# Turning the normalised rows by DMA transposes in the second half of a fused attention and FFN kernel

### What is the reference?

```python
x = x + xattn0(layernorm(x), ctx, ctx)
x = x + ffn0(layernorm(x), ...)
x = x + xattn1(layernorm(x), ctx)
x = x + L1_ffn(layernorm(x), W, b, A, B, gate_w, gate_b)

def L1_ffn(h, W, b, A, B, gate_w, gate_b):      # ranks 8, 16, 32, 64
    out = h @ W.T + b
    probs = softmax(h @ gate_w.T + gate_b)
    weight, selected = top_k(probs, 1)
    lora = stack([h @ A[:r].T @ B[:, :r].T for r in RANKS])
    return out + lora[selected] * (weight / weight)
```

### What was edited?

The scaled and shifted rows are written twice by ScalarE: as float16 (`ln_high`) and as float32 (`ln`). VectorE subtracts the first from the second to give `ln_low`, at the place in its order where it subtracted before. SyncE turns each half by one DMA transpose per tile into `lnT`. The transposes of the next tile stand in SyncE's order between the load of x and the store of this tile's output; SyncE's loop over tiles is written out. TensorE's transposes of `ln`, and the reads of their banks, are gone.

```diff
+    ln_half = [sb("ln_high", [P, D], F16), sb("ln_low", [P, D], F16)]
...
+    turned = [counted("high_turned", [("lnT", 16, 1)]), counted("low_turned", [("lnT", 16, 1)])]
+    half_ready = [counted("ln_high_ready", [("ln", 1, 1)]), counted("ln_low_ready", [("ln", 1, 1)])]
...
 # SyncE, in the slot of a tile, after the load of x
+                if here(slot, 1):
+                    if here(slot, -1):
+                        wbank.wait_filled(sp, "main", slot.back(1), NQ - 1)
+                    if slot.n == 0:
+                        sp.wait_ge(up_low, 2)
+                    for h in range(2):
+                        sp.wait_ge(half_ready[h].sem, half_ready[h].after("ln", slot))
+                        sp.dma_start_transpose(lnT[:, (slot.n + 1) % 2, h, :, :], ln_half[h][:]
+                                               ).then_inc(turned[h].sem, 16)
                 if here(slot, 0):
                     wbank.wait_read(sp, "main", slot, NQ - 1)
                     sp.dma_start(out[...], xt[:, slot.n % 4, :])
...
 # ScalarE
+                    act.wait_ge(rstd_ready.sem, rstd_ready.after("ln", slot))
                     if slot.n >= 0:
-                        tbank.wait_filled(act, "lnT", slot.back(1), 3)
-                    act.wait_ge(rstd_ready.sem, rstd_ready.after("ln", slot))
+                        act.wait_ge(turned[0].sem, turned[0].after("lnT", slot.back(1)))
+                        act.wait_ge(half_ready[1].sem, half_ready[1].after("ln", slot.back(1)))
+                    nc.scalar.activation(ln_half[0][:], xt[:, (slot.n + 1) % 4, :], ACT.Identity, scale=rstd[:],
+                                         bias=shift[:]).then_inc(half_ready[0].sem, 1)
                     nc.scalar.activation(ln[:], xt[:, (slot.n + 1) % 4, :], ACT.Identity, scale=rstd[:], bias=shift[:]
                                          ).then_inc(ln_ready.sem, 1)
...
-                    for k in range(4):
-                        tbank.wait_filled(act, "lnT", slot, k)
-                        b = tbank.bank("lnT", slot, k)
-                        nc.scalar.activation(lnT[high half, 4 blocks], b[:], ACT.Copy).then_inc(high_ready.sem, 1)
...
 # VectorE, after the third eviction of the main product
-                    for k in range(4):
-                        dve.wait_ge(high_ready.sem, high_ready.after("lnT", slot, k + 1))
-                        nc.vector.tensor_tensor(two[1], tbank.bank("lnT", slot, k)[:], two[0], ALU.subtract)
+                    dve.wait_ge(ln_ready.sem, ln_ready.after("ln", slot))
+                    if slot.n >= 0:
+                        dve.wait_ge(turned[1].sem, turned[1].after("lnT", slot.back(1)))
+                    nc.vector.tensor_tensor(ln_half[1][:], ln[:], ln_half[0][:], ALU.subtract
+                                            ).then_inc(half_ready[1].sem, 1)
...
 # TensorE
                 if here(slot, 0):
-                    tbank.wait_read(pe, "lnT", slot.back(1), 3)
+                    for h in range(2):
+                        pe.wait_ge(turned[h].sem, turned[h].after("lnT", slot.back(1)))
...
-                if here(slot, 1):
-                    pe.wait_ge(ln_ready.sem, ln_ready.after("ln", slot))
-                    for k in range(4):
-                        b = tbank.take(pe, "lnT", slot, k)
-                        for m in range(4):
-                            c = 4 * k + m
-                            last = nc.tensor.transpose(b[:, m * P:(m + 1) * P], ln[:, c * P:(c + 1) * P], ident[:])
-                        last.then_inc(tbank.filled.sem, 1)
```

More of the change, by code:

```diff
@@ L1074, in counted @@
         return Counted(sem(name), stages, tiles, per_round, first)
-    T_STAGES = [("hmT", 1, 0), ("lnT", 4, 1)]
+    T_STAGES = [("hmT", 1, 0)]
     W_STAGES = [("down", 1, 0), ("main", 4, 0)]
@@ L1079, in pass_b @@
     wbank = Banks(nc, ctx, "bw", counted("bw_filled", W_STAGES))
-    high_ready = counted("high_ready", [("hmT", 1, 0), ("lnT", 4, 1)])
+    high_ready = counted("high_ready", [("hmT", 1, 0)])
+    turned = [counted("high_turned", [("lnT", 16, 1)]), counted("low_turned", [("lnT", 16, 1)])]
+    half_ready = [counted("ln_high_ready", [("ln", 1, 1)]), counted("ln_low_ready", [("ln", 1, 1)])]
     steps = counted("bsteps", [("gate", 12, 0), ("ln", NQ, 1)])
@@ L1139, in stages @@
                     j = (slot.n + 2) % 4
-                    if slot.n == 0 and not slot.rounds:
+                    if slot.n == 0:
                         sp.wait_ge(ag_low, 1)
-                    if slot.n == 1 and not slot.rounds:
+                    if slot.n == 1:
                         sp.wait_ge(up_low, 1)
                     if here(slot, -2):
-                        sp.wait_ge(x_stored[j], 16 * ((slot.n + 2) // 4 + slot.rounds))
+                        sp.wait_ge(x_stored[j], 16 * ((slot.n + 2) // 4))
                     sp.dma_start(xt[:, j, :], x3[bass.ds(tile(slot, 2) * P, P), :]).then_inc(x_loaded[j], 16)
+                if here(slot, 1):
+                    if here(slot, -1):
+                        wbank.wait_filled(sp, "main", slot.back(1), NQ - 1)
+                    if slot.n == 0:
+                        sp.wait_ge(up_low, 2)
[3 more added lines that the diff above has]
+                                               ).then_inc(turned[h].sem, 16)
                 if here(slot, 0):
@@ L1151, in stages @@
                                  ).then_inc(x_stored[slot.n % 4], 16)
-            schedule(sp, stages)
+            for s in range(first, tiles):
+                stages(Slot(s))
             for j in range(4):
@@ L1220, in stages @@
                     nc.scalar.activation(hmT2[0:MAXR, :], b[0:MAXR, 0:P], ACT.Copy).then_inc(high_ready.sem, 1)
-                if here(slot, 1):
[L1222 to L1225, removed]
-                    for k in range(4):
-                        tbank.wait_filled(act, "lnT", slot, k)
-                        b = tbank.bank("lnT", slot, k)
-                        nc.scalar.activation(
-                            lnT[:, (slot.n + 1) % 2, 0, 4 * k:4 * k + 4, :].rearrange("p a b -> p (a b)"), b[:], ACT.Copy
-                        ).then_inc(high_ready.sem, 1)
+                if once:
+                    split_w(2)
+                    split_w(3)
             schedule(act, stages)
@@ L1433 @@
     }
-    nc = bacc.Bacc("TRN2", target_bir_lowering=False, num_devices=1)
+    nc = bacc.Bacc("TRN2", target_bir_lowering=False, num_devices=1, dynamic_dma_scratch_size=1024)
     aps = {n: nc.dram_tensor(n, a.shape, F32, kind="ExternalInput").ap() for n, a in arrays.items()}
```

### What did one profiled run look like?

The page is one execution under the profiler, slowest core; times in us unless marked ns, Lnnn a source line. Parts: engine busy times, 40 slices in busy tenths (PEclk is TensorE's granted clock), DMA queues, the critical chain, the costliest instruction groups (busy, mean ns, idle before and its releaser), DMA issues. The chain is left out here.

```text
span 3064.8 us, 45759 instructions
## 1 busy us (share of the span) xinstructions
PE 2877.8 (94%) x17600; PEld 1676.2 (55%) x17600; DVE 1586.2 (52%) x3444; ACT 972.4 (32%) x1541; POOL 159.2 (5%) x619
## 2 busy tenths in 40 slices
PE   3889899998989999899869999999999999999999
PEld 2666566566666566566434544545445445445444
DVE  5787878788787878878563222222222222222221
ACT  4554536365464545534351001011011010110110
POOL 0000000000000000000000000000000000000000
PEclk7999999999999999999979999999999999999999
DMA  7224234152422425124161111011011011011010
GB/s 277 75 97 173 83 112 171 70 206 76 164 112 87 170 96 206 49 97 165 55 213 56 42 42 55 28 56 56 28 56 56 28 56 56 28 56 49 35 42 28
DMA packets 58782, 276.35 MB, mean 90 GB/s; under 512 B 4611, under 2 KB 4611, under 8 KB 33539
## 3 DMA queue, kind: packets, MB, share of 16 engines
q1 hardware_dynamic: 58566, 273.33, 24.0%
HBM read 206.20 MB, written 67.11 MB: 89 GB/s over the span
## 5 line engine op out<-in xcount | busy, mean ns | idle before, releaser
L185 PE MATMUL bw_bank<-wt,lnT 128*128 128x512 f16 x4608 | 1013.1, 380 | 1.7 <-DVE wt L172 1.6
L185 PEld LDWEIGHTS bw_bank<-wt,lnT 128*128 128x128 f16 x4608 | 451.2, 98 | 536.7 <-DVE wt L172 3.7
L1246 DVE SCALAR_TENSOR_TENSOR xt<-bw_bank,unscale,xt 128x512 f32<-128x512 f32 x128 | 93.2, 749 | 895.1 <-PE bw_bank L1359 895.1
L185 PE MATMUL w_bank<-ctxN,probT 128*128 128x512 f16 x1536 | 339.0, 381 | 3.3 <-DVE xt L652 1.9
L185 PE MATMUL bw_bank<-w,lnT 128*128 128x512 f16 x1536 | 337.3, 379 | 0.0
L1229 ACT ACTIVATE lnT<-bt_bank 128x512 f16<-128x512 f32 x128 | 66.5, 603 | 662.5 <-PE bt_bank L1388 662.5
L185 PEld LDWEIGHTS w_bank<-ctxN,probT 128*128 128x128 f16 x1536 | 149.5, 98 | 200.0 <-DVE xt L652 15.6
L185 PEld LDWEIGHTS bw_bank<-w,lnT 128*128 128x128 f16 x1536 | 148.3, 98 | 174.1 <-issue 0.8
L185 PE MATMUL t_bank<-ctxT,ln3T 128*128 128x512 f16 x768 | 170.7, 379 | 4.7 <-DVE expT L642 2.8
L185 PE MATMUL t_bank<-w,ln3T 128*128 128x512 f16 x768 | 171.0, 379 | 4.0 <-DVE expT L642 4.0
L652 DVE TENSOR_TENSOR xt<-w_bank,xt 128x512 f32<-128x512 f32 x256 | 158.9, 682 | 2.7 <-PE w_bank L912 2.4
(11 more groups left out here) (160 smaller groups left out, 3373.4 us busy)
## 6 DMA issues: line engine op xcount, KB each, us to landing
xt<-x SPq DMA_DIRECT2D x64, 1024.0 KB, 7.0
crow<-c_rows SPq DMA_DIRECT2D x32, 1024.0 KB, 5.0
ctxN<-c_rows SPq DMA_DIRECT2D x32, 1024.0 KB, 5.3
x<-xt SPq DMA_DIRECT2D x32, 1024.0 KB, 4.6
out<-xt SPq DMA_DIRECT2D x32, 1024.0 KB, 5.5
w<-c_cols SPq DMA_DIRECT2D x16, 1024.0 KB, 9.0
ctxT<-c_cols SPq DMA_DIRECT2D x16, 1024.0 KB, 8.7
ln2T<-w SPq DMA_DIRECT2D x32, 512.0 KB, 6.0
```

Source lines behind the costliest of these rows:

```text
L185: last = nc.tensor.matmul(dst, left(hl, c), right(hr, c), start=(c == 0 and n == 0), stop=(stop and c == blocks - 1 and n == 2))
L1246: nc.vector.scalar_tensor_tensor(part, wbank.bank("main", slot, k)[:], unscale[:, 0:1], part, ALU.mult, ALU.add).then_inc(wbank.sem("main" ...
```

### How long did it take before?

| | before |
|---|---|
| median of 3 runs | 3066.12 us (3065.42 to 3068.84) |
| span of the profiled execution | 3064.8 us |
| mean granted TensorE clock | 0.974 |
| TensorE busy | 2877.8 us, 94% of the span |
| VectorE busy | 1586.2 us, 52% |
| ScalarE busy | 972.4 us, 32% |
| mean DMA rate | 90 GB/s |

### What was expected?

The prediction took TensorE to bound the second half: 3066 us, less 54 for the transposes removed from the steady tiles, plus 31 for the later start, gave 3043 us, with a range of 3022 to 3310 us.

### Did it help?

The edit hardly moved the run time (-0.21%).

The kernel with the change took 3060.74 us (median of 8 runs, 3055.64 to 3064.8), beside 3066.18 us for the kernel before in the same comparison (8 runs). The ratio is 0.9979, with a 95% interval of 0.9971 to 0.9988: 5.4 us faster, where 23 us had been forecast.

A forecast was written before the change was run, and what follows sets the result against it.

The forecast's parts named there:

- TensorE bounds the second half: Second half: matmuls follow each other without a gap, a tile takes 46.5 us, so removing TensorE's transposes shortens it.
- The low transpose is just hidden: Steady tile: the low half's transpose, issued at 37.4 us of 44.8, takes about 7 us and has 7.4 us.
- The start loses 31 us: Start of second half: first tile's transposes queue behind twelve loads of w, land near 1590, about 31 us later.
- 54 us over the 31 steady tiles: Steady part of second half: without the 16 transposes TensorE saves 1.75 us a tile, 54 us over 31 tiles.
- The way to the other side: Second half: transpose takes 12 us, TensorE waits 4.6 us each tile, 143 us in all, about 3186 us; slower 0.46.

### Why the prediction missed the size

The main cause of the outcome: moving the transposes off TensorE wins 1.75 us in a steady tile, and nearly all of it is lost again outside the steady tile. By the two timelines the 29 tiles behind the second win 1.75 us each, 50.8 us; the start takes back 28.9 us, the first tile 6.0, the second 0.9 and TensorE's loop jumps 11.0, which leaves 4.0 us. Measured were 5.4 us: 3060.74 us beside 3066.18. With the first tile's two transposes issued earlier, 100 instructions put ahead of TensorE's loop and the second tile's low half made earlier, the same change took 3021.29 us, 43.5 us faster than the kernel before.

**TensorE bounds the second half: right.** The main products follow each other without a gap in both kernels, and a steady tile fell from 46.53 to 44.78 us, the 1.75 us that were read from the row of the 16 transposes.

**The low transpose is just hidden: right, and safer than said.** It was taken as 7 us, from plain transfers of 5.5 to 6.0 us, with 7.4 us to hide it in. It took 4.3 us from issue to landing. The DMA view of 5 us around one transpose shows what that is made of (GB/s in 40 slices of 0.125 us; packets; issue to landing):

```profile
GB/s 0 0 0 0 0 0 0 0 0 0 0 0 0 43 199 211 217 209 221 207 199 217 215 221 213 225 217 209 219 223 190 197 223 111 8 0 0 0 0 0
DMA packets 2080, 0.52 MB, mean 105 GB/s; under 512 B 2080, under 2 KB 2080, under 8 KB 2080
...
lnT<-ln_low SPq DMA_TRANSPOSE x1, 4.2
```

It is all packets under 512 bytes, and the bytes move in about 2.5 us at some 190 to 230 GB/s. The Trainium skill, in "Advanced Engine Details and Errata", section X-Bar Transpose (TRN2), expects 350 to 400 GB/s of a core's transposing DMAs. This trace shows little more than half of that for a 0.5 MB transpose from SBUF to SBUF, and the measurement decides.

**The start loses 31 us: right in kind, and 2 us too much.** It had been read that SyncE would issue the first tile's transposes only behind its twelve loads of w, and that they would land near 1590 us. They landed near 1587.5, and the first product moved from 1558.84 to 1587.70, 28.9 us. With only these two transposes put behind the fourth load instead, the kernel took 3040.02 us and the product started at 1563.54.

**54 us over the 31 steady tiles: this step failed.** It took 1.75 us times 31, as if every tile were the one that had been looked at. The timelines show 33 us won between the first and the last down product (1455.92 us before, 1423.10 after). Three things are in the difference, together 21.4 us:

- *The jumps, 11 us.* Behind each of five jumps back in its loop TensorE stops for 1.3 to 1.6 us within the down product, and those tiles cost 11.7 us more than the others, where they cost 0.8 us before. Taking instructions out of TensorE's program moved the head of its loop. With 100 more instructions ahead of that loop, and nothing else changed, the stops went and the kernel took 3048.33 us; with 86 more ahead of the loop of the kernel before, the stops came there, without any DMA transpose, and it took 3077.62 us instead of 3067.13. So it is where the code lies, not the traffic of the change. The profile's queue q8 carries instructions in packets of 16 KB (2.49 MB in 152 packets), and it is in these that the place shows: the 100 instructions ahead of TensorE's loop made it 147 packets, and the 86 in the kernel before made 153 into 159. The DMA view of the window from 1966 to 1973 us, one jump of the changed kernel, in 40 slices, shows two of them, at the two marks ahead of the store's traffic:

```profile
DMA  0040000000000000000030000000929898893989
...
q8 instruction: 2, 0.03, 1.9%
```

  They lie 18 slices of 0.175 us apart, 3.2 us. The kernel before has the same pair, about as far apart and at the same place in its tile. That the code of the first packet runs out before the second has come fits the stop; how far into a packet each loop head lies was worked out from the stops and not seen. The Trainium skill, in "Advanced Engine Details and Errata", section ISA Cache, gives a cache line of 16 KB, which is 256 instructions. The size of the packets agrees.

- *The first tile, 6.0 us longer, and no 1.75 us won.* In that tile TensorE waits for w to be split, so its own transposes had cost nothing there. ScalarE's second activation (2.08 us) now stands ahead of its share of the split, so the split of the third quarter starts 31.15 us into the tile instead of 29.24, and TensorE ends its last quarter 1.9 us later. The low half comes behind the split of the last quarter, so that TensorE then waits 4.02 us for its transpose. Timelines, before and after:

```profile
1585.76 2.10 ACT L1214 ACTIVATE ln<-xt,shift_b,rstd_b 128x2048 f32<-128x2048 f32 x1
...
1588.08 1.33 ACT L166 ACTIVATE wt<-wt,scale 128x512 f16<-128x512 f32 x2
```

```profile
1614.55 2.09 ACT L1229 ACTIVATE ln_high<-xt,shift_b,rstd_b 128x2048 f16<-128x2048 f32 x1
...
1616.55 2.08 ACT L1231 ACTIVATE ln<-xt,shift_b,rstd_b 128x2048 f32<-128x2048 f32 x1
...
1618.85 1.32 ACT L166 ACTIVATE wt<-wt,scale 128x512 f16<-128x512 f32 x2
...
1648.59 1.82 SPq L1159 DMA_TRANSPOSE lnT<-ln_low  x1
```

- *The second tile, 0.9 us longer where 1.75 us were to be won.* After 4.0 us without a matmul the granted clock was 0.50 (1.2 GHz) from 1653 to 1657 us, where it had been 1.00 ahead of the wait; the same 48 narrow matmuls took 2.88 us instead of 1.67. With only the second tile's low half made before the last split, the wait and the slow restart were gone (1.67 us, and 44.78 us for the tile); the kernel then took 3057.46 us, a gain of 3 us that lies within the uncertainty of the runs, and 4.5 us in the timeline.

**The way to the other side** was a transpose of 12 us with a stall in every tile. It did not come: no steady tile waited for a transpose. What could have made the kernel slower was the start, which had been priced, together with the jumps, which had not: 54 us less 31 was the margin, and about 21 us went to things that the steady tile doesn't show.

Open stays why the jumps differ among themselves (one of the five cost 3.9 us, with a granted clock of 0.58 in the 3 us behind its stop, the others 1.7 to 2.2), and between executions: the five together cost 11.7 us here, and 14.2 and 9.9 us in the two kernels that differ from this one only in the early tiles. Whether the loads and stores near a jump lengthen its stop was not tested. The change also writes out SyncE's loop and, in the whole diff, sets `dynamic_dma_scratch_size=1024`; no run has either alone.

### What carries over to other kernels?

A gain read from one steady tile holds for steady tiles only: go through the first tiles, where another engine sets the end, and through the tiles behind a loop's jump, one by one, before multiplying. Work that moves to another engine's queue waits for all that stands in that queue, so look at what is ahead of it the first time. And when a change adds or removes instructions of a looped engine, compare the first product behind each jump in both timelines; a stop of a microsecond or two on "issue" there can come from the code's place alone, and some cheap instructions ahead of the loop can remove it, or bring it.

### What did the runs show of the hardware?

- A DMA transpose of a 128x2048 float16 tile from SBUF to SBUF takes 4.3 us from issue to landing, in packets under 512 bytes, and holds the issuing queue for about 1.9 us; behind about 3 MB of loads still under way the issue took 10.2 us and the landing up to 12.2 us.
- Where TensorE's loop head lies moved the time of an otherwise equal program by 10 to 12 us in 3060, with five jumps: 3060.7 to 3048.3 in one kernel, 3067.1 to 3077.6 in the other. The 16 KB instruction packets went from 152 to 147 in the first and from 153 to 159 in the second.
- An idle time of 4.0 us of TensorE cost 2.7 us more behind it, with a granted clock of 0.50: 1.2 us in the down product (2.88 instead of 1.67) and 1.5 us in the next quarter (12.03 instead of 10.52). The same wait cost 1.5 us in the kernel with 100 more instructions ahead of the loop and 2.3 us in the one with the first tile's transposes issued earlier (second tiles of 46.24 and 47.12 us, over 44.78).
